# States of a chunked recurrence as 32 x 32 blocks in the array's row and column groups

## The chip, the cores and the metric

The kernel runs on one core of one Trainium2 chip. The metric is the device time of one execution in microseconds. One execution was also profiled; all rows below come from it. Engines are called as in the profile: PE (TensorE, its weight loads apart as PEld), DVE (VectorE), ACT (ScalarE), POOL (GpSimd), SP (SyncE).

## What is computed

Two layers of a vision model on 32 images of 96 x 96 pixels. Each image becomes 37 tokens of 256 channels. Layer 0 mixes tokens with a linear recurrence and has a mixture of 8 experts; layer 1 has differential attention and a mixture of 32 experts with a shared one. The change touches the recurrence alone. The reference does it token by token, with 16 heads of 16 channels:

```python
wd = jnp.exp(-jnp.exp(w))
def step(S, ins):
    r_t, k_t, v_t, w_t = ins
    kv = jnp.einsum('bhi,bhj->bhij', k_t, v_t)
    y_t = jnp.einsum('bhi,bhij->bhj', r_t, S + u[None, :, :, None] * kv)
    return (w_t[..., None] * S + kv, y_t)
```

S is one 16 x 16 matrix for each head of each image.

## The kernel before, in words

The program is a chain of phases with a barrier of all engines between them: `phase_tokens`, `phase_wkv` (the recurrence), `phase_blocks`, `phase_qkv`, `phase_pairs`, `phase_route`, `phase_experts`. Only `phase_wkv` (lines 506 to 846) is rebuilt, and of it only the part that goes by states.

**The tiling.** Channels lie on partitions, 128 at a time, so an image has two rows and there are 64 rows of 37 tokens; rows 0 to 31 are one half of the channels, rows 32 to 63 the other. Token 0 stands alone, the 36 others make 3 chunks of 12. Inside a chunk the sum over earlier tokens is made distance by distance on DVE. This is the list `pieces` (line 559): 27 pieces, 6 of distance 1 (352 columns), 20 of distances 2 to 11 (96 x (12 - d) columns, two for each distance), one of distance 12 (768 columns). For piece n DVE multiplies r, decay and k (`multiply`, line 702), PE adds up over each head by a product with `head_ones` and lays the sum over the head's channels (`head_sums`, line 649), DVE multiplies with v (`times_v`, line 730) and adds to y (`add_y`, line 739). `carry` (line 719) brings the decays to the next distance. `multiply` runs three pieces ahead (`QB` = 3 buffers) and waits for the head sum of three pieces before; PE has two buffers of sums (`AB` = 2).

**The states.** What flows over a chunk's bound is made by states, one for each row and each of the two bounds. `turn` (line 587) transposes v and the decayed keys, four rows at a time (32 tokens' room for each), so that tokens lie on partitions: 8 groups of v and 16 of keys, copied out by ACT at line 818. Then come 32 batches. A batch is four rows that sit on the same 32 partitions of four groups, at one bound. Its steps are:

- `outer(i)`, line 610, PE: four products of keys and v (13 or 25 tokens long) that give four 128 x 128 matrices in the buffer `po[i % 2]`. Only the 16 x 16 blocks on the diagonal are wanted.
- the mask: three of four batches on ACT, as eight activations with the columns of `head_mask` (line 834); each fourth on DVE, as one multiplication with `head_ones` (`mask`, line 747). Masked states go to six buffers.
- `apply(pair)`, line 622, PE: for each row of a pair of batches the 24 weight columns of `faded` (r times the decay since the bound, two chunks of 12) with the 128 columns of the state, added over the two bounds, into `py`.
- after eight batches ACT copies `py` to `y_tok` (`take_y`, line 820), PE transposes it (`turn_y`, line 640) and DVE adds it to y (`add_state`, line 755).

**The order of the work.** PE's is written out at lines 658 to 678. After the transposes and the first six head sums come 35 slots. A slot holds one `outer`, in each second one from the fifth on an `apply` of the batch three slots back, in four of them a `turn_y`, and then head sums up to `due(slot)`, which spreads the other 21 over the slots. `outer(i)` waits for the mask of batch i - 2. DVE's order is the loop at lines 789 to 804: in iteration n `multiply(n + 3)`, `times_v(n)`, `carry`, `add_y(n - 1)`, and, where it is due, a `mask` and an `add_state`. ACT works through the masks and copies in order. POOL only clears paddings (lines 843 to 846), SP is not used in the phase.

## Time and profile before

| | us |
|---|---|
| three runs | 1107.87, 1110.07, 1112.94 (median 1110.07) |
| the profiled execution | 1119.89 |
| its span, first to last instruction | 1118.1 |
| PE busy in the span | 998.5 |
| PEld busy | 883.4 |
| DVE busy | 541.5 |
| ACT busy | 326.1 |
| POOL busy | 267.0 |
| mean granted clock of PE | 0.897 of 2.4 GHz |

All times inside the program are counted from the span's start. Busy time is the union of an engine's records; records of PE overlap, since its products are pipelined and their ends are modelled, so a count of records times their mean length is more than the busy time. A group's mean is the length of one record, not the distance between two. "Idle before" is the time for which the engine stood before those records, with what ended it. A granted clock of 0.50 is 1.2 GHz and 1.00 is 2.4 GHz. A row of a view in order of time merges neighbouring records of one kind: its length goes from the start of the first to the end of the last.

### The profile page before, as it was taken

The page shows a single profiled execution, that of the slowest core. Times are in us where ns is not written, and L with a number is a line of the kernel's source. Part 1 is how long each engine was busy: PE and PEld are TensorE (multiplying, and loading weights), DVE is VectorE, ACT ScalarE, POOL GpSimd, SP SyncE. Part 2 cuts the span into 40 slices and gives each one's busy share as a digit, 9 for nine tenths or more (in the row PEclk, how much of TensorE's full clock was granted, in tenths as well). Part 3 has the DMA queues.
Part 4 walks back from the last instruction along what each step waited for, and adds up shares of the span by engine and source line. Part 5 has one row for each costly group of instructions (what it writes and reads, how often), then busy time and mean ns, then how long its engine had stood idle before and what let it go on. Part 6 is the DMA issues. An engine that isn't in the chain of part 4 may idle for free. (4 is left out here: it accounts for less than half of the span.)

```text
span 1118.1 us, 17759 instructions
## 1 busy us (share of the span) xinstructions
PE 998.5 (89%) x6935; PEld 883.4 (79%) x6935; DVE 541.5 (48%) x927; ACT 326.1 (29%) x673; POOL 267.0 (24%) x195
## 2 busy tenths in 40 slices
PE   8999778898968999999699695993999999999997
PEld 6856555676757998898487585873999999999997
DVE  1653696443553111011230497335666667676764
ACT  0332243342121211111043585121233233323331
POOL 0024200000003454443200375022223223232410
PEclk9879978896858999999689698785999999999999
DMA  7000000000048999897200001001423242323211
GB/s 274 1 1 0 1 1 1 1 1 26 1 148 317 316 320 320 297 332 240 62 1 1 2 1 58 1 1 30 164 90 125 72 143 72 137 78 106 108 43 44
DMA packets 22909, 110.00 MB, mean 98 GB/s; under 512 B 4646, under 2 KB 12518, under 8 KB 17224
## 3 DMA queue, kind: packets, MB, share of 16 engines
q0 software_dynamic: 8736, 61.35, 16.1%
q1 hardware_dynamic: 14120, 47.91, 12.7%
q8 instruction: 37, 0.61, 0.2%
q14 instruction: 16, 0.13, 0.0%
HBM read 101.72 MB, written 7.53 MB: 98 GB/s over the span
## 5 line engine op out<-in xcount | busy, mean ns | idle before, releaser
L1676 PE MATMUL moe_pu<-hi,moe_whi 128*128 128x392 f32 (+1 forms) x408 | 107.5, 345 | 4.7 <-DVE moe_wlo L1734 4.7
L1676 PE MATMUL moe_pu<-hi,moe_wlo 128*128 128x392 f32 (+1 forms) x408 | 107.2, 344 | 0.0
L1676 PE MATMUL moe_pu<-lo,moe_whi 128*128 128x392 f32 (+1 forms) x408 | 107.1, 344 | 0.0
L1410 PE MATMUL moe_ps<-moe_xt,moe_wt_area 128*128 128x128 f32 x832 | 99.2, 278 | 0.0
L1410 PEld LDWEIGHTS moe_ps<-moe_xt,moe_wt_area 128*128 128x128 f32 x832 | 97.1, 195 | 0.1
L1422 PE MATMUL moe_ps<-moe_wt_area,moe_hid 128*128 128x256 f32 x416 | 93.9, 379 | 0.0
L1499 DVE TENSOR_SCALAR moe_yb<-moe_ps,row_gates 128x256 f32<-128x256 f32 x26 | 12.6, 484 | 161.7 <-PE moe_ps L1422 161.7
L1756 DVE TENSOR_TENSOR moe_hlo<-moe_hid,moe_hhi 128x784 fp32r<-128x784 f32 (+1 forms) x51 | 65.2, 1278 | 47.4 <-ACT moe_hhi L1726 47.4
L1422 PEld LDWEIGHTS moe_ps<-moe_wt_area,moe_hid 128*128 128x128 f32 x416 | 77.2, 190 | 9.4
L1750 DVE TENSOR_TENSOR moe_act_out<-moe_pu,moe_act_out 128x392 f32<-128x392 f32 (+1 forms) x102 | 57.4, 564 | 53.3 <-PE moe_pu L1676 52.9
L1726 ACT ACTIVATE moe_hhi<-moe_hid 128x784 fp32r<-128x784 f32 (+1 forms) x51 | 44.0, 864 | 127.5 <-DVE moe_hid L1754 127.5
L1676 PEld LDWEIGHTS moe_pu<-hi,moe_whi 128*128 128x128 f32 x408 | 75.7, 190 | 5.0 <-DVE moe_wlo L1734 5.0
L1724 ACT ACTIVATE moe_act_out<-moe_pu 128x392 f32<-128x392 f32 (+1 forms) x102 | 50.8, 499 | 98.6 <-PE moe_pu L1676 98.4
L1642 POOL CAST moe_whi<-raw 128x1536 fp32r<-128x1536 f32 x16 | 23.5, 1467 | 232.1 <-PE moe_pd L1689 212.1
L1676 PEld LDWEIGHTS moe_pu<-lo,moe_whi 128*128 128x128 f32 x408 | 75.7, 189 | 0.0
L1676 PEld LDWEIGHTS moe_pu<-hi,moe_wlo 128*128 128x128 f32 x408 | 75.7, 189 | 0.0
L1549 ACT ACTIVATE moe_hid<-moe_ps 128x512 f32<-128x512 f32 x52 | 31.0, 597 | 151.4 <-PE moe_ps L1410 151.4
L1294 POOL DMA_INDIRECT moe_wt_area<-in_blocks,weight_rows x26 | 24.6, 947 | 199.4 <-DVE weight_rows L1151 191.8
L1644 POOL TENSOR_TENSOR moe_wlo<-raw,moe_whi 128x1536 fp32r<-128x1536 f32 x16 | 65.5, 4093 | 1.3
L1754 DVE TENSOR_TENSOR moe_hid<-moe_spread,moe_act_out 128x784 f32<-128x784 f32 (+1 forms) x51 | 61.4, 1204 | 5.6 <-DMA moe_spread<-gate_rows 0.4
L1307 POOL DMA_INDIRECT sums<-moe_yb,add_rows x26 | 41.7, 1604 | 82.0 <-DMA sums<-moe_yb,add_rows 60.1
L1689 PE MATMUL moe_pd<-moe_hhi,moe_whi 128*128 128x392 f32 (+1 forms) x204 | 53.6, 344 | 2.6 <-DVE h L1762 2.6
(333 smaller groups left out, 1834.5 us busy)
## 6 DMA issues: line engine op xcount, KB each, us to landing
moe_spread<-gate_rows SPq DMA_DIRECT2D x17, 1184.0 KB, 6.6
raw<-in_moe SPq DMA_DIRECT2D x17, 768.0 KB, 7.8
x_rows<-raw SPq DMA_DIRECT2D x5, 256.0 KB, 2.2
moe_wt_area<-sums SPq DMA_DIRECT2D x5, 256.0 KB, 4.4
raw<-in_wqkv SPq DMA_DIRECT2D x1, 1024.0 KB, 5.2
r<-in_patches SPq DMA_DIRECT2D x2, 432.0 KB, 5.1
k<-in_patches SPq DMA_DIRECT2D x1, 864.0 KB, 6.5
w<-in_patches SPq DMA_DIRECT2D x1, 864.0 KB, 8.2
```

What stands on the lines that cost most here:

```text
L1307: pool.indirect_dma_start(c.sums[:, :], bass.IndirectOffsetOnAxis(ap=c.add_rows[:, b:b + 1], axis=0), yb[b % YB][:, :], None, compute_op=A ...
L1410: last = pe.matmul(pu[b % 2][j // 4][:, j % 4, :], up_at(wt[b % WB], k, j), xt[b % 2][:, k, :], start=(k == 0), stop=(k == KH - 1))
L1422: last = pe.matmul(pd[b % 2][:, 0:C], hid[b % 2][:, j, :], down_at(wt[b % WB], j), start=(j == 0), stop=(j == UP - 1))
L1549: act.activation(hid[b % 2][:, 4 * q:4 * q + 4, :], pu[b % 2][q][:, :, :], ACT.Silu).then_inc(hid_ready, 1)
L1644: pool.tensor_tensor(wlo[b][:, :], raw[b][:, 0:WIDTH], whi[b][:, :].bitcast(F32), ALU.subtract).then_inc(split_done, 1)
L1676: last = pe.matmul(pu[j][:, 0:w], up_at(wt[b], k, j), xt[:, k, at], start=(n == 0), stop=(n == 5))
L1689: last = pe.matmul(pd[:, m, 0:w], down_at(wt[b], j, m), xt[q][:, j, 0:w], start=(n == 0), stop=(n == 3 * DOWN - 1))
L1724: act.activation(o[:, j, 0:w], pu[bank][:, 0:w], ACT.Silu).then_inc(act_done, 1)
L1726: act.activation(hhi[q][:, :, 0:w], hid[q][:, :, 0:w], ACT.Copy).then_inc(hi_ready, 1)
L1750: dve.tensor_tensor(act_out[q][:, a, 0:w], pu[2 * a + 1][:, 0:w], act_out[q][:, a, 0:w], ALU.mult).then_inc(multiplied, 1)
L1754: dve.tensor_tensor(hid[q][:, :, 0:w], spread[b][:, :, at], act_out[q][:, :, 0:w], ALU.mult).then_inc(weighted, 1)
L1756: dve.tensor_tensor(hlo[q][:, :, 0:w], hid[q][:, :, 0:w], hhi[q][:, :, 0:w].bitcast(F32), ALU.subtract).then_inc(hid_split, 1)
```

## The change

Instead of 128 x 128 matrices of which an eighth is wanted, each product makes one 32 x 32 block (two heads) at one row group and one column group of the array (`tile_position`). Sixteen such blocks, four by four, have room in the array at a time. All 16 groups-at-a-bound of one half of the channels are made in one step of 256 products into four banks `pq`, one for each row group; two activations on ACT, with the two columns of `side_mask`, write the wanted 16 columns of each block and zeros elsewhere (128 x 1024 elements each). `apply` of a half is again 256 products, with 32-column windows of `faded` (padded with zeros to 64 columns a row), into the same banks. One copy of 1024 columns by ACT, 8 transposes and two additions on DVE finish the half. There are no masks on DVE, no slots, and `py` and its clearing are gone. PE's order is: `outer(0)`, head sums 6 and 7, `apply(0)`, head sums 8 and 9, `turn_y(0)`, head sums 10 to 12, `outer(1)`, 13 and 14, `apply(1)`, 15 and 16, `turn_y(1)`, 17 to 26. `outer(1)` waits for `add_state(0)`, since all steps share the banks; DVE adds the states in iterations 10 and 17.

The diff, cut to its core (left out: the slices of `faded` as piece 26 reads them, the batch and slot helpers that go, and `side_mask` in place of `head_mask` where it is allocated and made on the host: column s is 1 on partitions whose head is s modulo 2):

```diff
@@ -290,7 +290,7 @@
-                sp.dma_start(c.head_mask[:, :], d["head_mask"]).then_inc(c.scan_tables_loaded, 16)
+                sp.dma_start(c.side_mask[:, :], d["side_mask"]).then_inc(c.scan_tables_loaded, 16)
...
@@ -512,13 +512,8 @@
     HALF = ROWS // 2
     BLK = 32
     GROUPS = HALF // 4
-    BATCHES = 2 * GROUPS * 2
-    APPLY_LAG, TURN_LAG = 3, 2
-    EARLY = 6
-    YGROUP = 8
     QB, AB, ZB = 3, 2, 2
-    MBUF = 6
-    HEADS_P = P // HS
+    TURN_HS, STATE_AT = 4, (10, 17)
     with ExitStack() as ctx:
         sb = lambda name, shape, dt=F32: ctx.enter_context(nc.sbuf_tensor(f"wkv_{name}", shape, dt))
         sem = lambda name: c.sem(f"wkv_{name}")
...
@@ -529,25 +524,27 @@
-        faded = sb("faded", [P, ROWS, CHUNKS_T + 1, LEN])
-        y_tok = sb("y_tok", [P, 4, P])
+        FADED_AT, FADED_ROW = (0, LEN, 44), 64
+        WINDOWS = (slice(12, 44), slice(32, 64))
+        faded = sb("faded", [P, ROWS, FADED_ROW])
+        y_tok = sb("y_tok", [P, GROUPS, P])
-        spare = c.raw_all[:, 2 * RAW - 5 * 4 * P:2 * RAW].rearrange("p (i b n) -> p i b n", b=4, n=P)
-        state = [spare[:, i] for i in range(5)] + [sb("state5", [P, 4, P])]
+        SLOTS = 2 * GROUPS
+        state = c.raw_all[:, 2 * RAW - 4 * SLOTS * BLK:2 * RAW].rearrange("p (b n) -> p b n", b=4)
-        po = [ctx.enter_context(nc.psum_tensor(f"wkv_po{i}", [P, 512], F32)) for i in range(2)]
-        py, py_t = (ctx.enter_context(nc.psum_tensor(f"wkv_{name}", [P, 4, P], F32)) for name in ("py", "py_t"))
+        pq = ctx.enter_context(nc.psum_tensor("wkv_pq", [P, 4, 512], F32))
+        po = [pq[:, i, :] for i in range(2)]
-        masked_act, masked_dve = sem("masked_act"), sem("masked_dve")
+        masked = sem("masked")
...
@@ -600,50 +586,44 @@
                     if n % 2:
                         last.then_inc(turned, 1)
 
-                def wait_masked(i):
-
-                    if by_vector(i):
-                        pe.wait_ge(masked_dve, (i + 1) // 4)
-                    else:
-                        pe.wait_ge(masked_act, (i + 1 - (i + 1) // 4) * HEADS_P)
-
-                def outer(i):
-
-                    half, gs, bound, b = batch(i)
-                    pe.wait_ge(turned_done, 3 * GROUPS // 2 - (i == 0))
-                    if i >= 2:
-                        wait_masked(i - 2)
-                    rows = slice(BLK * b, BLK * b + (LEN + 1, 2 * LEN + 1)[bound])
-                    for j, g in enumerate(gs):
-                        last = pe.matmul(po[i % 2][:, j * P:(j + 1) * P], keys_t[bound][rows, g, half * P:(half + 1) * P],
-                                         v_t[rows, g, half * P:(half + 1) * P], start=True, stop=True)
+                def outer(half):
+
+                    pe.wait_ge(turned_done, 3 * GROUPS // 2)
+                    if half:
+                        pe.wait_ge(state_added, 2 * half)
+                    for bound in range(2):
+                        for g in range(GROUPS):
+                            at = (bound * GROUPS + g) * BLK
+                            for b in range(4):
+                                rows = slice(BLK * b, BLK * b + (LEN + 1, 2 * LEN + 1)[bound])
+                                for j in range(4):
+                                    cols = slice(half * P + BLK * j, half * P + BLK * (j + 1))
+                                    last = pe.matmul(pq[BLK * j:BLK * (j + 1), b, at:at + BLK], keys_t[bound][rows, g, cols],
+                                                     v_t[rows, g, cols], start=True, stop=True, tile_position=(BLK * b, BLK * j))
                     last.then_inc(outer_out, 1)
 
-                def apply(pair):
-
-                    half, gs, bound, b = batch(2 * pair)
-                    group, first = divmod(pair, YGROUP // 2)
+                def apply(half):
+
                     pe.wait_ge(faded_ready, 2)
                     pe.wait_ge(cleared, 2)
-                    for bound in range(2):
-                        wait_masked(2 * pair + bound)
-                    if first == 0 and group:
-                        pe.wait_ge(y_taken, group)
-                    for j, g in enumerate(gs):
-                        for bound in range(2):
-                            last = pe.matmul(py[BLK * b:BLK * b + 2 * LEN, j, :],
-                                             faded[:, half * HALF + 4 * g + b, 1 + bound:3 + bound, :].rearrange("p c x -> p (c x)"),
-                                             state[(2 * pair + bound) % MBUF][:, j, :], start=(bound == 0), stop=(bound == 1),
-                                             tile_position=(0, BLK * b))
+                    pe.wait_ge(masked, 2 * (half + 1))
+                    for g in range(GROUPS):
+                        for b in range(4):
+                            row = half * HALF + 4 * g + b
+                            for j in range(4):
+                                for bound in range(2):
+                                    at = (bound * GROUPS + g) * BLK
+                                    chans = slice(BLK * j, BLK * (j + 1))
+                                    last = pe.matmul(pq[BLK * b:BLK * (b + 1), j, g * BLK:(g + 1) * BLK], faded[chans, row, WINDOWS[bound]],
+                                                     state[chans, b, at:at + BLK], start=(bound == 0), stop=(bound == 1),
+                                                     tile_position=(BLK * j, BLK * b))
                     last.then_inc(applied, 1)
 
-                def turn_y(group):
-
-                    pe.wait_ge(y_taken, group + 1)
-                    if group:
-                        pe.wait_ge(state_added, group)
-                    for j in range(4):
-                        last = pe.transpose(py_t[:, j, :], y_tok[:, j, :], c.ident_p[:, :])
+                def turn_y(half):
+
+                    pe.wait_ge(y_taken, half + 1)
+                    for g in range(GROUPS):
+                        last = pe.transpose(pq[:, g // 4, (g % 4) * P:(g % 4 + 1) * P], y_tok[:, g, :], c.ident_p[:, :])
                     last.then_inc(y_turned, 1)
 
                 def head_sums(n):
...
@@ -665,15 +645,14 @@
                     if n % 4 == 3:
                         head_sums(done)
                         done += 1
-                for slot in range(BATCHES + APPLY_LAG):
-                    if slot < BATCHES:
-                        outer(slot)
-                    if slot > APPLY_LAG and (slot - APPLY_LAG) % 2:
-                        apply((slot - APPLY_LAG) // 2)
-                    for group in range(STATE_GROUPS):
-                        if turn_y_slot(group) == slot:
-                            turn_y(group)
-                    while done < due(slot):
+                for step, until in ((outer, 8), (apply, 10), (turn_y, 13)):
+                    step(0)
+                    while done < until:
+                        head_sums(done)
+                        done += 1
+                for step, until in ((outer, 15), (apply, 17), (turn_y, NP)):
+                    step(1)
+                    while done < until:
                         head_sums(done)
                         done += 1
 
...
@@ -744,24 +723,17 @@
-                def mask(i):
-
-                    dve.wait_ge(outer_out, i + 1)
-                    if i >= MBUF:
-                        dve.wait_ge(applied, (i - MBUF) // 2 + 1)
-                    dve.tensor_tensor(state[i % MBUF][:, :, :], po[i % 2][:, :].rearrange("p (b n) -> p b n", n=P),
-                                      over_halves(c.head_ones[:, :], 4), ALU.mult).then_inc(masked_dve, 1)
-
-                def add_state(i, n):
-
-                    dve.wait_ge(y_turned, i + 1)
-                    dve.wait_ge(y_added, n)
-                    target = y[:, 16 * i:16 * (i + 1), 1 + LEN:SEQ]
-                    dve.tensor_tensor(target, py_t[:, :, :].rearrange("p j (b x) -> p (j b) x", x=BLK)[:, :, 0:2 * LEN], target,
-                                      ALU.add).then_inc(state_added, 1)
-                    dve.wait_ge(state_added, i + 1)
-
-                dve.memset(py[:, :, :], 0.0).then_inc(cleared, 1)
+                def add_state(half):
+
+                    dve.wait_ge(y_turned, half + 1)
+                    dve.wait_ge(y_added, STATE_AT[half])
+                    for part in range(2):
+                        first = half * HALF + part * 16
+                        target = y[:, first:first + 16, 1 + LEN:SEQ]
+                        dve.tensor_tensor(target, pq[:, part, :].rearrange("p (r x) -> p r x", x=BLK)[:, :, 0:2 * LEN], target,
+                                          ALU.add).then_inc(state_added, 1)
+                    dve.wait_ge(state_added, 2 * (half + 1))
+
...
@@ -781,9 +753,9 @@
-                dve.tensor_tensor(faded[:, :, 0:2, :].rearrange("p r c x -> p r (c x)"), r[:, :, 1:1 + 2 * LEN],
+                dve.tensor_tensor(faded[:, :, 0:2 * LEN], r[:, :, 1:1 + 2 * LEN],
-                dve.tensor_tensor(faded[:, :, 3, :], r[:, :, 1 + 2 * LEN:SEQ], reach[:, :, 2, :], ALU.mult).then_inc(faded_ready, 1)
+                dve.tensor_tensor(faded[:, :, 44:44 + LEN], r[:, :, 1 + 2 * LEN:SEQ], reach[:, :, 2, :], ALU.mult).then_inc(faded_ready, 1)
...
@@ -796,16 +768,9 @@
-                    for i in range(BATCHES):
-                        if by_vector(i) and due(i - 1) == n:
-                            mask(i)
-                    for i in range(len(state_after)):
-                        if state_after[i] == n and n < NP - 1:
-                            add_state(i, n)
+                    if n in STATE_AT:
+                        add_state(STATE_AT.index(n))
-                for i in range(len(state_after)):
-                    if state_after[i] >= NP - 1:
-                        add_state(i, NP)
...
@@ -817,30 +782,20 @@
                         target = v_t[:, n, :] if n < GROUPS else keys_t[(n - GROUPS) % 2][:, (n - GROUPS) // 2, :]
                         last = act.activation(target, po[pair % 2][:, (n % 2) * C:(n % 2 + 1) * C], ACT.Copy)
                     last.then_inc(turned_done, 1)
-                def take_y(group):
-
-                    act.wait_ge(applied, YGROUP // 2 * (group + 1))
-                    if group:
-                        act.wait_ge(y_turned, group)
-                    act.activation(y_tok[:, :, :], py[:, :, :], ACT.Copy).then_inc(y_taken, 1)
-
-                for i in range(BATCHES):
-                    if not by_vector(i):
-                        act.wait_ge(outer_out, i + 1)
-                        if i >= MBUF:
-                            act.wait_ge(applied, (i - MBUF) // 2 + 1)
-                        for head in range(HEADS_P):
-                            cols = slice(head * HS, (head + 1) * HS)
-                            act.activation(state[i % MBUF][:, :, cols],
-                                           po[i % 2][:, :].rearrange("p (b n) -> p b n", n=P)[:, :, cols],
-                                           ACT.Copy, scale=c.head_mask[:, head:head + 1]).then_inc(masked_act, 1)
-                    if i % YGROUP == APPLY_LAG - 1 and i >= YGROUP:
-                        take_y(i // YGROUP - 1)
-                take_y(STATE_GROUPS - 1)
+                for half in range(2):
+                    act.wait_ge(outer_out, half + 1)
+                    for side in range(2):
+                        cols = slice(side * HS, (side + 1) * HS)
+                        of_side = lambda t: t.rearrange("p b (s n) -> p b s n", n=BLK)[:, :, :, cols]
+                        act.activation(of_side(state), of_side(pq[:, :, :]), ACT.Copy, scale=c.side_mask[:, side:side + 1]).then_inc(masked, 1)
+                    act.wait_ge(applied, half + 1)
+                    act.activation(y_tok[:, :, :].rearrange("p g (j n) -> p j g n", n=BLK),
+                                   pq[:, :, 0:GROUPS * BLK].rearrange("p j (g n) -> p j g n", n=BLK), ACT.Copy).then_inc(y_taken, 1)
 
             @block.gpsimd
             def _(pool):
-                pool.memset(faded[:, :, 2, :], 0.0).then_inc(cleared, 1)
+                pool.memset(faded[:, :, 2 * LEN:44], 0.0).then_inc(cleared, 1)
+                pool.memset(faded[:, :, 44 + LEN:FADED_ROW], 0.0).then_inc(cleared, 1)
                 pool.memset(keys[0][:, :, LEN + 1:BLK], 0.0).then_inc(padded, 1)
                 pool.wait_ge(turned, GROUPS // 2)
                 pool.memset(keys[1][:, :, 2 * LEN + 1:BLK], 0.0).then_inc(padded, 1)
```

## Rows read from the trace of the kernel before

**Rows 1.** Stretch 157.0 to 270.4: us; busy (records) PE, PEld, DVE, ACT, POOL; clock; DMA

```profile
157.00:270.40 113.40, 99.41 (x593) 73.45 (x592) 59.37 (x97) 43.96 (x198) 0.00 (x0) 0.88 0.00 1
```

**Rows 2.** Waits in that stretch: engine, tile, line <- releaser: us, times, longest

```profile
DVE wkv_q L717 <- PE wkv_pa L655: 41.4, 14, 7.9
...
DVE wkv_z L737 <- PE wkv_pa L655: 12.0, 3, 4.6
...
PE wkv_po L618 <- DVE raw L752: 10.0, 4, 4.1
```

**Rows 3.** Groups on ACT in that stretch: count, busy us, mean ns, idle before

```profile
L834 ACT ACTIVATE raw<-wkv_po,head_mask 128x64 f32<-128x64 f32 x168 | 36.6, 343 | 36.7 <-PE wkv_po L618 36.7
...
L825 ACT ACTIVATE wkv_y_tok<-wkv_py 128x512 f32<-128x512 f32 x4 | 2.5, 626 | 13.4 <-PE wkv_py L634 13.4
```

**Rows 4.** PE in order of time: start us, length us, line, shapes, records

```profile
157.17 2.05 PE L618 MATMUL wkv_po<-wkv_v_t,wkv_keys_t 13*128 13x128 f32 x16
...
165.83 1.93 PE L634 MATMUL wkv_py<-raw,wkv_faded 128*24 128x128 f32 x16
...
167.69 1.72 PE L655 MATMUL wkv_pa<-wkv_q,head_ones 128*128 128x512 f32 x4
...
177.25 0.40 PE L634 MATMUL wkv_py<-raw,wkv_faded 128*24 128x128 f32 x2
...
218.71 3.61 PE L634 MATMUL wkv_py<-raw,wkv_faded 128*24 128x128 f32 x16
...
257.96 0.62 PE L634 MATMUL wkv_py<-raw,wkv_faded 128*24 128x128 f32 x2
```

**Rows 5.** Group on DVE in that stretch, the masks

```profile
L752 DVE TENSOR_TENSOR raw<-wkv_po,head_ones 128x512 f32<-128x512 f32 x6 | 4.1, 682 | 0.0
```

**Rows 6.** DVE in order of time, start of the stage

```profile
130.43 0.48 DVE L764 MEMSET wkv_py<- 128x512 f32 x1 [1.20 <-PEq L2137]
...
131.04 0.17 DVE L687 MEMSET wkv_left<- 128x128 f32 x1
```

**Rows 7.** PE in order of time, attention stage, at 1.2 and at 2.4 GHz

```profile
633.78 1.19 PE L1971 MATMUL pr_score<-raw 32*64 32x37 f32 x64 [1.77 <-DVE y L2039]
...
634.90 2.30 PE L1980 MATMUL pr_turned_w<-pair_ident,at_wts 128*74 128x74 f32 x16
...
658.09 0.86 PE L1971 MATMUL pr_score<-raw 32*64 32x37 f32 x64 [0.35 <-DVE y L2039]
...
658.88 1.29 PE L1980 MATMUL pr_turned_w<-pair_ident,at_wts 128*74 128x74 f32 x16
...
661.43 0.80 PE L1971 MATMUL pr_score<-raw 32*64 32x37 f32 x59 [0.21 <-DVE y L2039]
```

**Rows 8.** DVE in order of time, iterations 4 to 7

```profile
156.96 1.15 DVE L717 TENSOR_TENSOR wkv_q<-wkv_carried,k 128x960 f32<-128x960 f32 x1
...
162.56 1.05 DVE L717 TENSOR_TENSOR wkv_q<-wkv_carried,k 128x864 f32<-128x864 f32 x1
...
165.90 0.95 DVE L717 TENSOR_TENSOR wkv_q<-wkv_carried,k 128x768 f32<-128x768 f32 x1
...
169.67 0.68 DVE L752 TENSOR_TENSOR raw<-wkv_po,head_ones 128x512 f32<-128x512 f32 x1
```

**Rows 9.** Forms of multiply on DVE in that stretch

```profile
L717 DVE TENSOR_TENSOR wkv_q<-wkv_carried,k 128x768 f32<-128x768 f32 x2 | 1.9, 948 | 0.0
...
L717 DVE TENSOR_TENSOR wkv_q<-wkv_carried,k 128x480 f32<-128x480 f32 x2 | 1.3, 658 | 3.5 <-PE wkv_pa L655 3.5
```

**Rows 10.** DVE in order of time, end of the stage

```profile
267.39 0.96 DVE L737 TENSOR_TENSOR wkv_z<-wkv_pa,v 128x768 f32<-128x768 f32 x1 [4.55 <-PE wkv_pa L655]
...
269.75 0.56 DVE L760 TENSOR_TENSOR y<-wkv_py_t,y 128x384 f32<-128x384 f32 x1
```

**Rows 11.** The bf16 products of line 1391: ns min/median/max, first and last start us

```profile
L1391 PE MATMUL moe_ps<-moe_weighed,moe_at_row x60: 168/173/182, 346.8 to 348.3; 128*128 128x26 bf16 x54, 32*128 32x26 bf16 x6
```

More of the change, by code:

```diff
@@ L569, in view @@
             return t[:, 0:size(n)].rearrange("p (c r x) -> p c r x", c=cs.stop - cs.start, x=width(n))
-        due = lambda slot: EARLY + (slot + 1) * (NP - EARLY) // (BATCHES + APPLY_LAG)
-        STATE_GROUPS = BATCHES // YGROUP
-        turn_y_slot = lambda group: min(YGROUP * (group + 1) - 1 + APPLY_LAG + TURN_LAG, BATCHES + APPLY_LAG - 1)
-        state_after = [due(turn_y_slot(group)) for group in range(STATE_GROUPS)]
-        by_vector = lambda i: i % 4 == 3
-        def batch(i):
-            group, rest = divmod(i, YGROUP)
-            b, bound = divmod(rest, 2)
-            return group // 2, [group % 2 * 4 + j for j in range(4)], bound, b
         with nc.Block() as block:
@@ L713, in multiply @@
                         dve.wait_ge(faded_ready, 1)
-                        source = faded[:, :, 0, :].unsqueeze(1)
+                        source = faded[:, :, 0:LEN].unsqueeze(1)
                     other = spans(k, rows, cs, 0, LEN - d) if d < LEN else \
@@ L2142, in tower @@
             c.r, c.k, c.w = (rb(name, [P, KH, TOK]) for name in ("r", "k", "w"))
-            c.v, c.head_ones, c.head_mask = rb("v", [P, KH, TOK]), rb("head_ones", [P, P]), rb("head_mask", [P, P // HS])
+            c.v, c.head_ones, c.side_mask = rb("v", [P, KH, TOK]), rb("head_ones", [P, P]), rb("side_mask", [P, 2])
             phase(phase_tokens)
@@ L2203 @@
     put["head_ones"] = (row[:, None] // HS == row[None, :] // HS).astype(f)
-    put["head_mask"] = (row[:, None] // HS == np.arange(P // HS)[None, :]).astype(f)
+    put["side_mask"] = (row[:, None] // HS % 2 == np.arange(2)[None, :]).astype(f)
     put["router0"] = rows(a["L0_ffn_router_w"].T)
```

## The prediction

> **What bounds the kernel now.** I read the granted clock, then a table of stretches for the recurrence stage from the first outer product to its last addition (157.0 to 270.4 us), then who waited for whom there, then the stage in order of time. The first [rows 1] shows a stretch of 113.4 us in which PE is busy 99.4, DVE 59.4 and ACT 44.0: PE carries it, at a mean granted clock of 0.88, so (1 - 0.88)/0.5 = 24% of the time at 1.2 GHz and the rest at 2.4. The second [rows 2] shows what DVE does in the other 54 us: it waits 41.4 us in `multiply` and 12.0 us in `times_v`, both for the head sums of PE. PE in turn waits 10.0 us for masks made by DVE: `mask` stands behind a piece of DVE that waits for a head sum, and that head sum stands behind an outer product that waits for the mask. So the chain of the stage is PE's order of work, and what lies between two head sums in it is outer products, applications and their masks. ACT's 192 small masks [rows 3] are the third party: eight of 343 ns overlap into some 1.8 to 2.7 us between an outer product and the one two slots later.
>
> A float32 product shows as two records here. Two apply records take 0.40 us and sixteen 1.93, so one more costs (1.93 - 0.40)/14 = 0.109 us at 2.4 GHz; at 1.2 GHz (3.61 - 0.62)/14 = 0.214; the sixteen outer records of the first two slots take 2.05 [rows 4]. There are 128 products of each kind, 512 records: 56 us at the full clock, against 1.72 us for a head sum of 960 columns.
>
> **What the change removes.** On DVE the eight masks, of which a row shows six, 8 x 0.68 = 5.5 us [rows 5], and the memset of `py`, 0.48 us before the stage's chain [rows 6]. On ACT 192 masks (42 us of busy time [rows 3]); on PE 512 records. The waits between slots go with them.
>
> **What it adds, step by step.** Let X be PE's time for one of the four big steps (`outer(0)`, `apply(0)`, `outer(1)`, `apply(1)`). Each is 256 products of 32 columns on 32 weight columns, so 512 records, if such a product shows as two records like the float32 products above. The four steps are the whole question.
>
> The nearest row is the score product of the attention stage: 32 rows, 64 weight columns, 37 streamed columns, float32, on four row groups by two column groups, next to nothing else in size. Its 64 records start at 658.09 and the next full-array product starts at 658.88: 0.79/64 = 12.3 ns a record at the full clock; at 1.2 GHz 633.78 to 634.90, 17.5 ns [rows 7]. Neither fits tiles that run one after the other: 64 weight columns alone would be half of the 0.11 us that 128 take [rows 4]. So X is 512 x 12.3 = 6.3 us warm and 9.0 cold; with the clock share above 0.76 x 6.3 + 0.24 x 9.0 = 6.9 us, which I take. Lower bound: 16 places in the array instead of 8 halve it, X = 3.2, and the stalls below go to nothing. Upper bound: no overlap between blocks, a quarter of 0.109 for a quarter of the columns, 27 ns, X = 13.9.
>
> The order inside the steps is less favourable than the row's. In the score product the row group changes with each product; in `outer` four products in a row share a row group and differ in column group only; in `apply` two in a row share both. The Trainium skill, page "TensorE: Matmul & The Clock Gate", Part 3, says weight loads overlap running products only when the row group differs; taken at its word, `outer` would not overlap at all. The trace does not agree for the full array: apply records load 24 columns and outer ones 128, on the same row groups all the time, and both come every 0.11 us or little more, so the load hides [rows 4].
>
> DVE's cover: in iteration n it needs the head sum of piece n. Up to the first stall it runs from 156.96 to 162.56 (iterations 4 and 5), then 3.3 us (iteration 6, to 165.90) and 3.8 us (iteration 7, to 169.67) [rows 8]. Iterations 11 to 14 are added up from a `multiply`, a `times_v`, a carry and an `add_y` at 0.95 us for 768 columns and 0.66 for 480, and 0.1 for each 96 between and below [rows 9], less 0.3 of overlap an iteration: 3.0, 2.9, 2.6, 2.5.
> - `outer(0)`: PE needs X + 1.7 (head sum 6) from 157.2, where it starts today [rows 4], and DVE is covered until 162.6: stall X - 3.7.
> - `apply(0)`: head sum 7, X, head sum 8 (1.7 + X + 1.6) against iterations 6 and 7 (7.1): X - 3.8.
> - `outer(1)`: it waits for `add_state(0)` at the end of iteration 10; then X + 1.3 against 5.9: X - 4.6.
> - `apply(1)`: 1.1 + X + 1.1 against 5.1: X - 2.9.
> Together 4X - 15.0 = 12.6 us.
>
> Edits with one answer: ACT's two masks per half are 1024 elements; from 343 ns for 64 and 626 for 512 [rows 3] 0.95 us each, 1.9 together, hidden behind two head sums (3.4 and 2.4 us) that PE does meanwhile; without them PE would stand 1.9 us twice. The copy to `y_tok` (0.95 us) lies behind two head sums also. The 16 transposes and DVE's four additions of 384 stay. `add_state` now waits on work finished several pieces before. POOL clears 1280 + 512 elements a partition instead of 768 ahead of the clearing of `keys[0]`; DVE asks for that only after the 22 chained products of `leave` and `arrive`, so nothing. `outer(0)` waits for ACT's last copy, +0.3. No DMA is added or moved; `side_mask` takes the place of `head_mask` in the same queue slot.
>
> **The sum.** DVE's own work after 157.0: 59.4 - 5.5 = 53.9. Stalls at the four steps 12.6. The last piece of 768 columns waits 4.6 us for its head sum today [rows 10], because the last application and transposes stand ahead of it; alone it exposes 1.0. Head sums next to the steps (8.5 us in all) cost 24% more at the lower clock: 2.0. Sum 69.5; started 0.3 earlier (0.6 for the memset's slot, less 0.3), the stage ends at 226.2 instead of 270.3 [rows 10]: 44.1 us less. What follows only shifts: the next stage starts at a barrier. The profiled execution took 1119.9 us, 0.9% over the median of the runs, 1110.1; I take the difference off both: 1075.8 for one like it, median 1066.0.
>
> **The rivals.**
> - A: column groups do not overlap (no second product in a row group until the first is through). `outer` is 13.9, `apply` between 6.9 and 13.9. Against it: at 1.2 GHz the score product gives each of four row groups 16 records in 1.12 us, 70 ns each, and loading 64 of 128 columns at 0.214 us would be 107, so its two column groups do overlap [rows 4, 7]. For it: no row has four in a row. Time: 2 x 7.0 to 4 x 7.0 = 14 to 28 us dearer, 1080 to 1094.
> - B: PE is not fed fast enough. The bursts above are 32 products long; the steps are 256. The 60 bf16 products that start from 346.8 to 348.3 come every 25 ns [rows 11], which speaks against it, but they are short too. The dearest rate that rows leave open is that of the attention loop, 32 score products and 16 others from 658.09 to 661.43 [rows 7], 70 ns: X = 17.8, 44 us dearer, 1110. Half-way cases lie between. The Trainium skill, page "TensorE: Matmul & The Clock Gate", section "Wait — 56ns, not 53.3ns?", gives some 62 ns of decoding to a product where the hardware decoder is off; by it X would be an estimated 15.9 us and the time 1102; the bf16 products speak against it, as far as they go.
> - C, slower: a block's weights can't be loaded while its row group streams, so loading and streaming (27 ns each) add up inside each run of records that share a row group. `outer` is 512 x 54 = 27.8 us, `apply` (three of four records follow one on their own row group) 512 x 47 = 24. Stalls 103.6 - 15.0 = 88.6, 76 more than in the sum: 1142. It decides from a mean X of 17.9 (35 ns a record), where 4X - 15.0 eats the 44.1. The full-array rate of 0.109 us [rows 4] is against it. The rule of the Trainium skill, page "TensorE: Matmul & The Clock Gate", named above would come out so.
> - D: the stage shortens but gives part back, as PE falls to 1.2 GHz with fewer records in the late pieces and DVE waits at each: head sums of pieces 15 to 26 are about 8 us warm, so at most 8 more: 1074. It is inside the forecast's range.
>
> **How the numbers follow.** Forecast (with D) 0.62, A 0.18, B 0.12, C 0.08. The forecast's own range is 1053 (no stalls at the steps) to 1078 (D, and a us more for X). For 8 in 10 it reaches over A to 1094, leaving B and C (0.20) out; the low end is 1053. What a measurement can tell from no change is about 0.5%, 5.6 us: below 1104.5 is faster: the forecast, A and most of B, 0.88; within it the dear end of B, 0.04; above it C, 0.08.
>
> **What would show it.** Right: 1024 outer and 1024 apply records, each step 5 to 9 us from first to last start; DVE's waits in the stage near 15 us; no wait of PE for DVE's masks; the stage's last addition near 226. A shows as about 27 ns between outer records but less between apply ones; B as the same spacing in both steps, far over 12 ns, with PE's loads waiting for issue; C as over 50 ns in `outer`. The forecast fails if a step takes over 10 us, or if ACT's two masks take over 3 us and PE waits for them.

## The result, and the profile after

The changed kernel takes 1100.0 us (median of 11 runs, 1093.0 to 1112.75) against 1109.7 for the kernel before in the same rounds (11 runs, 1104.1 to 1119.1): ratio 0.989, 95% interval 0.986 to 0.992; the ratios here leave out runs of the slow state, over 1.5% above the fastest of their kernel, so that 1111.05 and 1112.75 count in this median and not in this ratio. That is faster by over 0.5%, as forecast, but by 1.1% and not by 4%, and above the range, which ended at 1094. Its profiled execution took 1102.55 us with a span of 1100.8.

First the page: the busy times and the line of the instruction queue. PE has 1536 more records and 42 us less busy time than before; the instruction queue moved 49 packets and 0.80 MB, where the page of before has 37 and 0.61.

```profile
PE 956.4 (87%) x8471; PEld 845.2 (77%) x8471; DVE 535.2 (49%) x918; ACT 288.9 (26%) x483; POOL 268.3 (24%) x196
...
q8 instruction: 49, 0.80, 0.3%
```

Line numbers have moved: in the changed kernel `outer` is L601, `apply` L617, `turn_y` L626, `head_sums` L635, DVE's `multiply` L696, `times_v` L716, `add_y` L724, `add_state` L733, ACT's masks L790 and the copy to `y_tok` L792. Next who waited for whom in the stretch 150 to 260 us (engine, tile, line, releaser: us, times, longest).

```profile
DVE wkv_q L696 <- PE wkv_pa L635: 46.9, 5, 11.8
...
PEld wkv_pq L601 <- issue: 17.8, 8, 2.6
PE wkv_pq L601 <- issue: 15.2, 7, 2.5
...
PEld wkv_pq L617 <- issue: 12.4, 7, 2.4
PE wkv_pq L617 <- issue: 11.0, 6, 2.3
```

Beside [rows 2]: the waits of PE for DVE's masks are gone, and so is nearly all of DVE's wait in `times_v` (12.0 us before, 2.1 now). The wait in `multiply` has not shrunk: 46.9 us in five waits, where 41.4 were fourteen. And PE has a wait that the table of before did not hold: 26 us for "issue", which is for nothing that another engine does. For weight loads alone such a wait is no news, as those of `outer` in the kernel before show (L618, 157.0 to 270.4 us):

```profile
PEld wkv_po L618 <- issue: 19.2, 22, 4.5
```

What is new is that the products on PE wait too. Where this wait stands shows in PE's order of time, `outer(0)`, a head sum pair, `apply(0)`, then the same of the second half.

```profile
154.28 1.55 PE L601 MATMUL wkv_pq<-wkv_v_t,wkv_keys_t 13*32 13x32 f32 x161 [0.27 <-ACT wkv_keys_t L783]
158.00 1.40 PE L601 MATMUL wkv_pq<-wkv_v_t,wkv_keys_t 13*32 13x32 f32 x128 [2.17 <-issue]
161.74 1.53 PE L601 MATMUL wkv_pq<-wkv_v_t,wkv_keys_t 25*32 25x32 f32 x128 [2.33 <-issue]
165.48 1.21 PE L601 MATMUL wkv_pq<-wkv_v_t,wkv_keys_t 25*32 25x32 f32 x95 [2.20 <-issue]
166.61 6.27 PE L635 MATMUL wkv_pa<-wkv_q,head_ones 128*128 128x512 f32 x8
172.82 1.67 PE L617 MATMUL wkv_pq<-raw,wkv_faded 32*32 32x32 f32 x151
176.12 1.43 PE L617 MATMUL wkv_pq<-raw,wkv_faded 32*32 32x32 f32 x128 [1.64 <-issue]
...
219.21 2.91 PE L617 MATMUL wkv_pq<-raw,wkv_faded 32*32 32x32 f32 x239
224.43 1.88 PE L617 MATMUL wkv_pq<-raw,wkv_faded 32*32 32x32 f32 x128 [2.31 <-issue]
227.89 1.88 PE L617 MATMUL wkv_pq<-raw,wkv_faded 32*32 32x32 f32 x128 [1.58 <-issue]
231.35 0.47 PE L617 MATMUL wkv_pq<-raw,wkv_faded 32*32 32x32 f32 x17 [1.58 <-issue]
231.75 4.10 PE L635 MATMUL wkv_pa<-wkv_q,head_ones 128*128 128x512 f32 x6
```

Look at the counts. Each burst after the first is 128 records, then PE stands 1.6 to 2.5 us, then 128 more; burst to burst is 3.46 or 3.74 us, with one of 4.01. Inside a burst the records come at 8.5 to 13 ns, the rate that was predicted. A product is two records on PE and two weight loads on PEld, so 128 records are 64 products and 256 instructions; 0.80 - 0.61 MB in 12 packets is 16 KB a packet. Twelve more packets of 256 instructions are 3072, which is what 768 more products of four instructions come to (1024 in place of 256). PE runs through one 16 KB packet of instructions and stands until the next is there.

The third view, a table of stretches, shows what the clock did: busy (records) of PE, PEld, DVE, ACT, POOL, then the granted clock. The rows are `outer(0)`, its head sums, and then `outer(1)`, its head sums, `apply(1)` and the head sums after it.

```profile
154.00:166.40 12.40, 5.43 (x510) 5.03 (x512) 4.93 (x8) 0.23 (x1) 0.00 (x0) 0.69 0.02 4
166.40:172.80 6.40, 6.40 (x35) 2.67 (x23) 2.58 (x3) 2.12 (x2) 0.00 (x0) 0.54 0.01 3
...
199.70:214.60 14.90, 6.30 (x512) 5.76 (x512) 5.89 (x8) 0.00 (x0) 0.00 (x0) 0.50 0.02 4
214.60:219.20 4.60, 4.60 (x15) 2.38 (x8) 1.91 (x4) 2.12 (x2) 0.00 (x0) 0.50 0.02 4
219.20:231.70 12.50, 7.03 (x513) 6.55 (x512) 3.22 (x5) 0.00 (x0) 0.00 (x0) 0.64 0.02 4
231.70:235.80 4.10, 4.10 (x16) 1.99 (x8) 1.62 (x4) 1.02 (x1) 0.00 (x0) 0.50 0.00 0
```

PE works 5.4 to 7.0 us in a step of 12 to 15, and the head sums that follow run at or near 1.2 GHz: 6.27 us for the eight records that take 3.4 at 2.4 GHz ([rows 4] has four at 1.72). DVE pays for both, at each of the four steps; here its order of time, the four first multiplies after a step and both ends of the stage.

```profile
127.30 0.17 DVE L666 MEMSET wkv_left<- 128x128 f32 x1 [1.20 <-PEq L2092]
...
170.22 1.06 DVE L696 TENSOR_TENSOR wkv_q<-wkv_carried,k 128x864 f32<-128x864 f32 x1 [11.29 <-PE wkv_pa L635]
...
188.10 0.96 DVE L696 TENSOR_TENSOR wkv_q<-wkv_carried,k 128x768 f32<-128x768 f32 x1 [10.68 <-PE wkv_pa L635]
...
217.29 0.66 DVE L696 TENSOR_TENSOR wkv_q<-wkv_carried,k 128x480 f32<-128x480 f32 x1 [11.70 <-PE wkv_pa L635]
...
234.18 0.56 DVE L696 TENSOR_TENSOR wkv_q<-wkv_carried,k 128x384 f32<-128x384 f32 x1 [11.76 <-PE wkv_pa L635]
...
252.83 0.96 DVE L716 TENSOR_TENSOR wkv_z<-wkv_pa,v 128x768 f32<-128x768 f32 x1 [2.14 <-PE wkv_pa L635]
...
256.21 0.12 DVE L1402 MEMSET moe_take<- 128x80 f32 x1 [1.13 <-PEq L2092]
```

From the stage's first memset to the first of the next stage it is 128.9 us; before it was 141.0 (130.43 [rows 6] to 271.44). This length is the measure used below, since what lies ahead of the stage and behind it scatters by some us from execution to execution (over the eight other profiles here the stage starts between 127.4 and 135.7 us).

### The profile page after: what moved, and what is told of

It is laid out like the page before. It is cut to its first block and busy times, and to the rows that moved or that the text cites. A ratio compares the mean times of both kernels' runs of the same rounds, so it can differ in the third digit from the quotient of the medians.

```text
span 1100.8 us, 20539 instructions
## 1 busy us (share of the span) xinstructions
PE 956.4 (87%) x8471; PEld 845.2 (77%) x8471; DVE 535.2 (49%) x918; ACT 288.9 (26%) x483; POOL 268.3 (24%) x196
## 3 DMA queue, kind: packets, MB, share of 16 engines
q0 software_dynamic: 8736, 61.35, 16.4%
```

## The experiments

The theory after this profile: **feed**. Instructions of a straight run reach PE in packets of 256; about one to two packets are at hand when a step begins, the others come one each 3.6 us or so, whatever they do. Rivals: **order** (products of one row or column group wait for each other, as A and C of the prediction have it), and **array** (so many small products simply take PE 12 us). All figures of one row of this table are from one profile, but for the times.

| kernel | median us (runs) | ratio to before | interval | stage us | DVE waits in `multiply` | packets |
|---|---|---|---|---|---|---|
| before | | | | 141.0 | 41.4 | 37 |
| the change | 1100.0 (11) | 0.989 | 0.986 to 0.992 | 128.9 | 46.9 | 49 |
| the change again | 1096.8 (4) | 0.986 | 0.979 to 0.993 | 126.4 | 44.4 | 49 |
| row groups first | 1100.6 (1) | 0.986 | none | 126.9 | 45.3 | 49 |
| steps in two parts | 1089.9 (4) | 0.978 | 0.971 to 0.984 | 110.5 | 30.6 | 49 |
| steps in four parts | 1080.4 (6) | 0.970 | 0.966 to 0.974 | 108.7 | 27.3 | 49 |
| bf16 | 1067.3 (4) | 0.957 | 0.954 to 0.960 | 98.0 | 15.8 | 41 |
| loop in second half | 1086.3 (4) | 0.973 | 0.969 to 0.976 | 115.8 | 34.2 | 43 |
| blocks of 64 | 1066.5 (6) | 0.957 | 0.951 to 0.963 | 97.4 | 15.1 | 41 |

**Row groups first.** The loops inside a step are turned round, so that neighbouring products lie in different row groups.

```
-   for b in range(4):
-       rows = ...
-       for j in range(4):
+   for j in range(4):
+       for b in range(4):
+           rows = ...
```

> The changed kernel with the row group changing at each product in both big steps (innermost loop over row groups). Theory (feed): PE's instructions arrive in blocks of 16 KB, 256 instructions, which are 64 float32 products or 128 records, and a block takes about 3.6 us; the order inside a block changes nothing: bursts of 128 records about 1.3 to 1.6 us long, 3.4 to 3.8 us from burst to burst, steps of 12 to 15 us, DVE waits near 45 us, time within 0.7% of the changed kernel's 1100. Rival (row groups serialise): records would follow each other faster and the steps would fall to 5 to 9 us, the time by 15 to 30 us.

PE in order of time, its first two bursts of `outer(0)` and two of `apply(0)`:

```profile
162.55 1.55 PE L601 MATMUL wkv_pq<-wkv_v_t,wkv_keys_t 13*32 13x32 f32 x161 [0.27 <-ACT wkv_keys_t L783]
166.40 1.47 PE L601 MATMUL wkv_pq<-wkv_v_t,wkv_keys_t 13*32 13x32 f32 x128 [2.30 <-issue]
...
182.95 1.34 PE L617 MATMUL wkv_pq<-raw,wkv_faded 32*32 32x32 f32 x128 [2.23 <-issue]
186.68 1.57 PE L617 MATMUL wkv_pq<-raw,wkv_faded 32*32 32x32 f32 x128 [2.39 <-issue]
```

The same 161 and 128 records, and again 3.73 us from burst to burst: the order of the groups changes neither. Order falls. It is a single run, so this rests on the trace and not on its time.

**Steps in four parts, steps in two.** The same products in the same order, with head sums put between: each step is cut in parts of 64 products with one head sum behind each, and in a second kernel two head sums behind each 128. `STATE_AT` becomes (14, 25).

```
+   PLAN = [(outer, 0, 0, 7), (outer, 0, 1, 8), (outer, 0, 2, 9), (outer, 0, 3, 10),
+           (apply, 0, 0, 11), (apply, 0, 1, 12), (apply, 0, 2, 13), (apply, 0, 3, 14), (turn_y, 0, None, 16), ...]
```

> The changed kernel with each big step cut into four parts of 64 products (one block of instructions each) and a head sum between the parts; nothing is left out, the same instructions in another order. Theory (feed): blocks are fetched while PE works on the head sums, so most gaps of 2.2 us hide; PE is no longer held for 12 to 15 us at a time, DVE's waits fall from 46 to 10 to 25 us, the stage ends at 220 to 238 instead of 255, time 1072 to 1085. Rival (the gap belongs to the small products, something like a drain or a queue that refills after each 128 records whatever lies between): each part still has its gap, the stage ends at 250 or later and the time stays within 1% of 1100.

> As e2_spread, but each big step cut into two parts of 128 products with two head sums between, so that two blocks of instructions stand together. Theory (feed): one block is at hand when a part begins, so one gap of some 2 us stays in each part; the result lies between the change (0.989) and e2_spread (0.970): 0.973 to 0.984. Rival (spreading helps only because DVE's additions of states and PE's order moved): as fast as e2_spread within 0.3%.

With four parts, PE in order of time:

```profile
158.25 1.04 PE L602 MATMUL wkv_pq<-wkv_v_t,wkv_keys_t 13*32 13x32 f32 x100 [0.47 <-issue]
159.22 1.88 PE L639 MATMUL wkv_pa<-wkv_q,head_ones 128*128 128x512 f32 x4
161.03 0.32 PE L602 MATMUL wkv_pq<-wkv_v_t,wkv_keys_t 25*32 25x32 f32 x24
162.10 1.09 PE L602 MATMUL wkv_pq<-wkv_v_t,wkv_keys_t 25*32 25x32 f32 x104 [0.75 <-issue]
163.11 1.72 PE L639 MATMUL wkv_pa<-wkv_q,head_ones 128*128 128x512 f32 x4
```

The records after one gap and before the next still add up to 128, those of the head sum counted in (100 + 4 + 24), and 3.85 us after one gap's end comes the next one's (158.25, 162.10): the packets keep their distance, but 1.8 us of head sum now lie inside it and the gap shrinks from 2.2 to 0.5 to 0.75 us. These head sums run at 1.72 to 1.88 us, close to full speed. The stage loses 20.2 us against the change. PE's waits for issue are 14.1 us in place of 26.2, so the feed's gaps are 12.1 of it; the rest comes with the new order, in which DVE gets head sums inside a step and the clock is higher (1.00 from 154.4 to 168.7 us, which holds all of `outer(0)`), and was not taken apart. DVE's waits, 27.3 us, came out above the 10 to 25 expected.

With two parts the stage is 110.5 us, 1.8 more than with four. The rival named for that run, that spreading helps because the additions and PE's order moved, is therefore not excluded by it; the ratios are 0.978 and 0.970, but their intervals meet (0.971 to 0.984 and 0.966 to 0.974), and in the two profiles most of the difference lies behind the stage (850.4 against 842.3 us), where nothing was changed. That array work takes 12 us is out: it would have been there still.

**bf16.** Keys, values, states and faded queries of these products are kept in bfloat16, so that a product is one pair of instructions in place of two. The state's part of the output has bfloat16's precision in this kernel.

```
-        faded = sb("faded", [P, ROWS, FADED_ROW])
+        faded = sb("faded", [P, ROWS, FADED_ROW], BF16)
-        v_t = sb("v_t", [P, GROUPS, C])
+        v_t = sb("v_t", [P, GROUPS, C], BF16)
```

> The changed kernel with keys, values, faded and states in bf16 (their products and sums lose precision), so that each product is two instructions (one load, one multiplication) instead of four; same 256 products a step and same order. Theory (feed): 128 products to a block, so steps of 4.5 to 7.5 us with gaps after each 128 products; DVE's waits fall by 20 to 30 us; time 1068 to 1082. Rival (a limit on the products themselves, such as 56 ns to decode or place each): steps stay at 12 to 15 us and the time at 1100.

`outer(0)`:

```profile
153.32 1.46 PE L601 MATMUL wkv_pq<-wkv_v_t,wkv_keys_t 13*32 13x32 bf16 x161 [0.15 <-ACT wkv_keys_t L783]
156.76 0.95 PE L601 MATMUL wkv_pq<-wkv_v_t,wkv_keys_t 25*32 25x32 bf16 x95 [1.98 <-issue]
```

Here 256 products are 256 records, and the first gap stands behind the 161st record, as in float32, though that is twice as many products. So it is instructions that are counted, not products or bytes of data. A step is 4.3 to 7.8 us, the stage 98.0. Steps, time (1067.3) and DVE's waits (31.1 us less) each lie a little outside what was expected, the last two on the side of a larger gain.

**Loop in the second half.** `outer(1)` and `apply(1)` do the first quarter of their products four times, in a loop of PE's own; the other three quarters of the second half's products are left out, and its part of the states with them. The number of products executed is the same.

```
+                    if half == 0:
+                        products(range(GROUPS))
+                    else:
+                        with pe.Fori(0, 4) as it:
+                            products(range(2))
```

> The changed kernel with the two big steps of the second half as loops of four rounds over the same 64 products each (the other three quarters of the second half's products are left out, a quarter is done four times; as many products are executed as before). The first half's steps stay straight. Theory (feed): the loop's body, one block long, is fetched once, so the second half's steps take 5 to 8 us against 12 to 15 for the first half's in the same run; time 10 to 20 us below the changed kernel's. Rival (execution limits, not the feed): both halves' steps last equally long and the time stays at 1100.

PE in order of time, `apply(0)` as straight code, then `outer(1)` and `apply(1)` as loops:

```profile
181.47 1.43 PE L624 MATMUL wkv_pq<-raw,wkv_faded 32*32 32x32 f32 x128 [1.88 <-issue]
185.20 1.86 PE L624 MATMUL wkv_pq<-raw,wkv_faded 32*32 32x32 f32 x128 [2.31 <-issue]
...
205.74 1.46 PE L602 MATMUL wkv_pq<-wkv_v_t,wkv_keys_t 13*32 13x32 f32 x120 [1.49 <-DVE y L745]
209.15 5.15 PE L602 MATMUL wkv_pq<-wkv_v_t,wkv_keys_t 13*32 13x32 f32 x392 [1.95 <-issue]
214.42 4.33 PE L647 MATMUL wkv_pa<-wkv_q,head_ones 128*128 128x512 f32 x8
218.68 1.46 PE L624 MATMUL wkv_pq<-raw,wkv_faded 32*32 32x32 f32 x128
220.35 4.53 PE L624 MATMUL wkv_pq<-raw,wkv_faded 32*32 32x32 f32 x384 [0.21 <-issue]
224.92 2.12 PE L647 MATMUL wkv_pa<-wkv_q,head_ones 128*128 128x512 f32 x6
```

This is the sharpest of the tests: one kernel, one kind of product, and only where the instructions come from differs. Straight, 128 records and a gap; in a loop, 392 in 5.15 us and 512 in 6.2 us with one gap of 0.21. The gap of 1.95 us in `outer(1)` falls in the loop's first round, after 120 records; with it the step takes 8.7 us, over the 5 to 8 expected. The predicted X of 6.9 us was near what PE needs for these products: 6.2 us at the full clock, 13.1 ns a record or 6.7 us at the low one. The packets fall from 49 to 43, as 384 products of four instructions less in the program should: 1536 instructions, six packets. A loop's body is 256 instructions.

The last row shows the second effect alone. The six records behind `apply(1)` take 2.12 us here and 4.10 in the changed kernel. The granted clock, in a table of stretches of this kernel, is 1.00 in `apply(1)` and behind it:

```profile
209.10:214.40 5.30, 4.96 (x392) 4.43 (x393) 2.37 (x4) 0.06 (x1) 0.00 (x0) 0.50 0.00 0
...
218.70:224.90 6.20, 5.81 (x513) 5.38 (x513) 3.47 (x6) 0.00 (x0) 0.00 (x0) 1.00 0.01 3
224.90:227.00 2.10, 2.08 (x8) 1.15 (x9) 0.78 (x2) 1.02 (x1) 0.00 (x0) 1.00 0.00 0
```

So in `apply(1)` small products without gaps had the full clock, behind head sums at a mean of 0.54, and handed it on; the 392 of `outer(1)`, behind a gap of 1.95 us, stayed at 0.50. In the changed kernel PE stands at every packet of `apply(1)`, and the records behind it run at 0.50.

**Blocks of 64.** A version to beat both: 64x64 blocks that hold four heads of 16 channels, in place of 32x32 with two (the masks take out the cross terms of four heads instead of two), 16 rows at a time, in eight steps of 64 products, one packet of 256 instructions each. It has half the products of the change and leaves nothing out.

```
-    TURN_HS, STATE_AT = 4, (10, 17)
+    TURN_HS, STATE_AT = 4, (8, 12, 16, 20)
-                                     v_t[rows, g, cols], start=True, stop=True, tile_position=(BLK * b, BLK * j))
+                                     v_t[rows, 4 * first + g, cols], start=True, stop=True, tile_position=(BLK * b, 64 * j))
+                for part in range(4):
+                    for step, until in ((outer, 8), (apply, 9), (turn_y, 10)):
+                        step(part)
```

> Nothing left out. Blocks of 64 x 64 (four heads) at 32 x 64 tiles for the outer products and 64 x 32 tiles for the application, 16 rows of images at a time: eight steps of 64 products instead of four of 256, so 2048 instructions of PE for them instead of 4096; four masks of 512 elements on ACT for each of the four parts. Theory (feed): 8 blocks of 256 instructions with head sums between, so a step takes 1.6 to 3.8 us, DVE waits 5 to 20 us in the stage, the stage lasts 90 to 105 us against 129 for the change and 141 before, ratio to the kernel before 0.955 to 0.97. Rival (what made the change slow is the small products' own time or their drains, not their number of instructions): a step takes as long for each product as the change's, 56 ns, 3.6 us, with gaps inside each, and ACT's sixteen masks come on top; the stage lasts 110 or more, ratio 0.975 or over.

Its first steps and its third `outer`, PE in order of time:

```profile
157.14 1.59 PE L602 MATMUL wkv_pq<-wkv_v_t,wkv_keys_t 13*64 13x64 f32 x128 [0.16 <-ACT wkv_keys_t L780]
...
163.19 1.48 PE L618 MATMUL wkv_pq<-raw,wkv_faded 64*32 64x64 f32 x128
...
189.40 1.57 PE L602 MATMUL wkv_pq<-wkv_v_t,wkv_keys_t 13*64 13x64 f32 x115 [3.60 <-DVE y L730]
193.06 0.51 PE L602 MATMUL wkv_pq<-wkv_v_t,wkv_keys_t 25*64 25x64 f32 x13 [2.09 <-issue]
```

A block of twice the width and length costs no more per record at the full clock (128 in 1.5 us); at 0.50 the 128 of the second `outer` take 2.34 us, where the changed kernel's take 1.54. A step of one packet passes without a gap as long as the packets are at hand; in the second half, where pieces are short and packets are used up faster, gaps of 0.8 to 2.3 us come back, and three of the eight steps take 4.0 to 4.2 us, over the 3.8 expected. 1066.5 us, 4.3% (3.7 to 4.9) below the kernel before and 2.8% below the changed kernel (1096.8) on its own chip. It is the best of the kernels here that compute all in float32. It changes three things at once, the width, the rows at a time and the spread of the head sums over the steps; which gives more was not tried.

**The change again**, beside the two last kernels on their chip, nothing edited:

> The changed kernel once more, on the chip of its neighbours: ratio to the kernel before 0.985 to 0.993 by every theory. It is there so that the others can be set against it.

0.986, and the bursts of 128 at the same places. The table uses it as the second reference.

## Why the prediction was right and wrong

What held: the direction; the counts (512 records for each step, 1024 of each kind); the rate inside a burst; the waits of PE for DVE's masks are gone; ACT's masks (1.06 us each, 0.95 predicted) lie behind head sums; DVE's own work. The score product's 12.3 ns a record [rows 7], on which X stood, is borne out by the loop's 12.1 at the same clock; its 17.5 at the low clock is not, as the loop's `outer(1)` has 13.1.

**The step that failed is X**, the time of a big step. 6.9 us was predicted, with "the forecast fails if a step takes over 10 us"; measured are 12.2, 11.8, 14.7 and 12.4 us from first to last start, mean 12.8. The row it was taken from was a burst of 64 records, the steps are 512; what a burst costs was right, and what a straight run of 1024 instructions costs is another quantity, set by the packets. That is **rival B**, whose mechanism came about with 0.12 of chance, and its sign as named: the same spacing in both kinds of step and PE's loads waiting for issue (17.8 and 12.4 us). The second sign alone would have proved little, since the loads waited 19.2 us before the change too; that the products wait decides. Its price was too dear by X = 17.8 for 12.8. The rows against it ([rows 7, 11]) were short bursts, and short bursts are just what this mechanism spares: the first 161 records of `outer(0)` pass freely.

The rest of the sum closes. The stage was to be 141.0 - 44.1 = 96.9 us and is 128.9, 32.0 longer:
- X: four times 12.8 - 6.9 = 23.6.
- Head sums next to the steps. DVE's four stalls are 11.29 + 10.68 + 11.70 + 11.76 = 45.4; 4 x 12.8 - 15.0 = 36.2 of it is the steps, so 9.2 is left, where 2.0 stood for head sums at a lower clock: 7.2. Read one by one, the six head sums that DVE waits for last 3.6, 2.6, 3.3, 2.6, 1.9 and 2.4 us, 16.4 in place of the 8.5 in the sum: 7.9, so 5.9 beyond the 2.0. The other 1.3 is the last record of each step (0.6) and a shorter cover of DVE at `outer(0)` (0.7). I had taken the clock share of before (0.88) for a stretch in which PE would stand half of the time; it is 0.66 from 150 to 256 us.
- The last piece waits 2.1 in place of 1.0: 1.1.

Together 31.9 of 32.0. A and C fall by the first experiment: no spacing of 27 ns in `outer`, none of 50. The rule named there from the Trainium skill, page "TensorE: Matmul & The Clock Gate", Part 3, does not decide here either, since the runs with and without neighbours in one row group have bursts of the same counts and spacing. D, the late pieces at the low clock, leaves nothing visible: the sum closes without it.

The 62 ns a product that the Trainium skill, page "TensorE: Matmul & The Clock Gate", section "Wait — 56ns, not 53.3ns?", gives where the hardware decoder is off made an estimated 1102 in the prediction, and the result is 1100. That they are so near is chance, for the mechanism is not that one. A cost of decoding would lie between all products, and the trace has 17 to 26 ns between products of a burst and 1.6 to 2.5 us after each 64th. The loop decides it: same products, no such cost.

Another page bears on it: the Trainium skill, page "Runtime: NRT & Kernel Launch", section "Instruction fetch mechanics", tells that instructions come in blocks of 16 KiB, 256 instructions, over a queue of their own. The trace agrees to the record (128 records and 128 loads a burst). The same section of the Trainium skill holds that crossing a block is mostly hidden, because instructions are issued more slowly than they are fetched. Here the trace disagrees: a block takes 1.4 us or so to issue and 3.6 to arrive. The same section of the Trainium skill also warns that a taken branch costs a fetch where its target is not among the blocks at hand. In the loops of 256 instructions there was, after the first round, no gap over 0.21 us.

What is open in part: what the 3.6 us of a packet are made of. A table of stretches of 0.2 us of the changed kernel shows one transfer between two bursts; it books the whole of it in one stretch, here with a DMA share of 0.34 (of 16 engines) and 82 GB/s:

```profile
159.20:159.40 0.20, 0.20 (x23) 0.07 (x7) 0.00 (x0) 0.00 (x0) 0.00 (x0) 0.50 0.34 82
```

The share stands for 0.34 x 16 x 0.2 = 1.1 us of transfer. PE took up the packet before at 158.00 and went on at 161.74. So the transfer begins 0.1 to 1.4 us after the one and ends 1.2 to 2.5 us before the other, by whether it is booked at its end or its start. The next two lie alike, at 162.8 to 163.0 and 166.4 to 166.6, behind bursts that began at 161.74 and 165.48. This fits a queue that calls for a packet only when PE takes up the one before it, but no kernel was made that shows it, or what the time on either side of the transfer is.

## What to carry to other kernels

Count instructions, not only array time, when a full-array product is cut into blocks: a float32 product is four, and a straight run of them is fed at about 256 per 3.6 us, 14 ns an instruction, past the first one or two packets. Put other PE work between packets (1.8 us of it left gaps of 0.5 to 0.75 us here), make the blocks as wide as the mask allows, or loop, and price a long run by a row of like length. PE that stands also hands the low clock to what comes next: here some 6 us on top of 23.6.

## What was not expected of the hardware

- A packet of 16 KB of instructions each 3.46 to 4.01 us on PE, in bursts of exactly 128 records and 128 loads, at 8.5 to 13 ns a record inside.
- When a step begins after full-array work, 120 to 239 records pass before the first gap (161, 151, 120, 239 in the four steps): one to nearly two packets are at hand, not more.
- In a loop 392 records took 5.15 us at a granted clock of 0.50 and 512 took 6.2 at 1.00: 13.1 and 12.1 ns a record. These are `outer` and `apply`. In straight bursts of 128 an `outer` burst takes 1.40 to 1.54 us, 1.53 and 1.54 at 0.50, so the clock hardly tells; an `apply` burst takes 1.43 at 1.00 and 1.88 at 0.50.
- An `apply` product on 64 rows with 64 streamed columns costs hardly more per record (1.48 us for 128) than one of 32 by 32 (1.43), both at a clock of 1.00.
